# Compact halves of q and v placed by ScalarE, and alternating output halves in token generation

### Which function is being tuned?

```python
K = exp(dtA[:, :, None] * t)                        # 64 x 64 x 1024
h = 2.0 * einsum('chn,hnl->chl', Cc, K).real        # token generation
h = concatenate([h, embedding(x_txt)], axis=1)
# attention(_layernorm(h)), per token, among its 32 heads of 32:
q, k, v = (x @ w.T + b for w, b in ((wq, bq), (wk, bk), (wv, bv)))
scores = einsum('bshd,bstd->bsht', q, k) / sqrt(32)
h = h + einsum('bsht,bstd->bshd', softmax(scores), v)
x = _layernorm(h)
probs, sel = top_k(softmax(x @ gate_W.T), 2)
h = h + x @ W_base.T + 2.0 * experts(x, probs / sum(probs), sel)
```

### Which lines change?

ScalarE now rounds q (and v) into a compact f16 buffer d_hi with one instruction over 128 partitions (high_q, high_v); VectorE makes the compact low half from it with one subtraction over 128 partitions (low_q, low_v), in place over the front of the f32 values; and ScalarE copies both halves into diag with four instructions of 32 partitions each (place). VectorE's eight diagonal subtractions of a step go; low_q stands behind the bias of k, low_v behind the low half of x1T. Before it overwrites kvT VectorE waits for the placement of v's low half. In tokgen the two loops are exchanged, so that consecutive products write output partitions 0 to 63 and 64 to 127 in turn. Some small buffers share memory to make room for d_hi.

```diff
@@ -74,10 +74,9 @@
         ident = const_sb[:, NM + NE:NM + NE + P]
         ident16 = sb("ident16", [P, P], F16)
         biasT = sb("biasT", [P, 3, 32], F32)
+        d_hi = sb("d_hi", [P, D], F16)
         idx_all = sb("idx_all", [P, NIT], U32)
...
@@ -92,11 +91,12 @@
         rs1 = sb("rs1", [P, 2], F32)
         rs2 = sb("rs2", [P, 2], F32)
         smax = sb("smax", [P, 32], F32)
-        ssum = sb("ssum", [P, 32], F32)
-        srec = sb("srec", [P, 32], F32)
-        moe = sb("moe", [P, 96], F32)
+        ssum = smax
+        srec = ssum
+        moe = sb("moe", [P, 58], F32)
         midx = sb("midx", [P, 8], U32)
         hsf = sb("hsf", [P, NL], F32)
+        ssq, root = (hsf[:, 32 * i:32 * i + 32].rearrange("p (n k) -> p n k", n=4) for i in range(2))
         hs2 = sb("hs2", [P, 2, NL], F16)
         hsT = sb("hsT", [P, P], F16)
 
@@ -133,6 +133,7 @@
         x1T = view(D).bitcast(F16).rearrange("p (s k t) -> p s k t", s=2, k=KC)
         qT = view(D)
         kvT = view(D)
+        q_lo, v_lo = (x.bitcast(F16)[:, 0:D] for x in (qT, kvT))
 
         def stage(c, count=1):
 
@@ -495,24 +496,23 @@
 
             def evac(n, u):
 
+                dve.wait_ge(S["proj"], 6 * n + u + 1)
                 dst = (qT, kvT, kvT)[u // 2].rearrange("p (t b) -> p b t", b=32)[:, 16 * (u % 2):16 * (u % 2) + 16, :]
-                dve.wait_ge(S["proj"], 6 * n + u + 1)
                 v.transpose(dst, pj[u % 2][:, :].rearrange("p (b t) -> p b t", t=32)).then_inc(S["evac"], 1)
 
             def add_bias(n, w):
+                dve.wait_ge(S["evac"], 6 * n + 2 * w + 2)
                 t3 = (qT, kvT, kvT)[w].rearrange("p (t b) -> p t b", b=32)
-                dve.wait_ge(S["evac"], 6 * n + 2 * w + 2)
                 v.scalar_tensor_tensor(t3, t3, QKV_DOWN, biasT[:, w, :][:, None, :].broadcast_to([P, 32, 32]),
                                        ALU.mult, ALU.add).then_inc(S["biased"], 1)
 
-            def diag_lo(src, hi_sem, lo_sem, n, quadrants=range(G)):
-                for r in quadrants:
-                    q = slice(32 * r, 32 * r + 32)
-                    dve.wait_ge(S[hi_sem], G * n + r + 1)
-                    ins = v.tensor_tensor(diag[q, 1, :, q], src[q, :].rearrange("p (t b) -> p t b", b=32),
-                                          diag[q, 0, :, q], ALU.subtract)
-                if r == G - 1:
-                    ins.then_inc(S[lo_sem], 1)
+            def low_q(n):
+                dve.wait_ge(S["q_hi"], n + 1)
+                v.tensor_tensor(q_lo, qT, d_hi[:, :], ALU.subtract).then_inc(S["q_lo"], 1)
+
+            def low_v(n):
+                dve.wait_ge(S["v_hi"], n + 1)
+                v.tensor_tensor(v_lo, kvT, d_hi[:, :], ALU.subtract).then_inc(S["v_lo"], 1)
 
             def first_norm(n, slot, kind, q):
                 if kind == "tok":
@@ -616,6 +615,7 @@
             dve.wait_ge(S["scale"], 3)
             add_bias(0, 2)
             split_lo(1, x1T, "x1_hi", "x1_lo")
+            low_v(0)
             scale_weight("b")
 
             back = 1.0 / (X_SCALE * QKV_DOWN)
@@ -654,10 +654,8 @@
                 dve.wait_ge(S["ssum_d"], 2 * j + 2)
                 v.tensor_scalar(srec[:, :], ssum[:, :], P_SCALE, None, ALU.mult).then_inc(S["srec_d"], 1)
 
-                diag_lo(kvT, "dv_hi", "dv_lo", j, (0, 1))
                 if more:
                     evac(j + 1, 0)
-                diag_lo(kvT, "dv_hi", "dv_lo", j, (2, 3))
                 dve.wait_ge(S["pnorm"], j + 1)
                 v.transpose(pT, prob).then_inc(S["pT_d"], 1)
                 dve.wait_ge(S["p_hi"], j + 1)
@@ -668,9 +666,11 @@
                 if make:
                     first_norm(j + 2, (s + 2) % 3, kind, q)
                 if more:
+                    dve.wait_ge(S["dv_lo"], G * (j + 1))
                     for u in (2, 3):
                         evac(j + 1, u)
                     add_bias(j + 1, 1)
+                    low_q(j + 1)
 
                 dve.wait_ge(S["ctx_ps"], j + 1)
                 v.transpose(pT.rearrange("p (h d) -> p h d", d=32),
@@ -693,11 +693,12 @@
                     norm_apply(j + 2, (s + 2) % 3, mv1, rs1, "rstd1", "xn1")
                 split_lo(j, x2T, "x2_hi", "x2_lo")
                 if more:
-                    diag_lo(qT, "dq_hi", "dq_lo", j + 1)
                     evac(j + 1, 5)
                     add_bias(j + 1, 2)
                 if make:
                     split_lo(j + 2, x1T, "x1_hi", "x1_lo")
+                if more:
+                    low_v(j + 1)
 
                 lg, e8, p8, t8 = (moe[:, 8 * k:8 * k + 8] for k in range(4))
                 w0, w1 = moe[:, 32:40], moe[:, 40:48]
@@ -783,11 +784,37 @@
                     act.wait_ge(S["proj"], before)
                 a.activation(xT[:, 0, :, :].rearrange("p k t -> p (k t)"), ps_t[:, :], ACT.Copy).then_inc(S[done], 1)
 
-            def diag_hi(src, done):
-                for r in range(G):
+            def high_q(n):
+                act.wait_ge(S["biased"], 3 * n + 1)
+                a.activation(d_hi[:, :], qT, ACT.Copy).then_inc(S["q_hi"], 1)
+
+            def high_v(n):
+                act.wait_ge(S["biased"], 3 * n + 3)
+                a.activation(d_hi[:, :], kvT, ACT.Copy).then_inc(S["v_hi"], 1)
+
+            def place(part, src, done, quadrants):
+
+                for r in quadrants:
                     q = slice(32 * r, 32 * r + 32)
-                    a.activation(diag[q, 0, :, q], src[q, :].rearrange("p (t b) -> p t b", b=32), ACT.Copy)\
+                    a.activation(diag[q, part, :, q], src[q, :].rearrange("p (t b) -> p t b", b=32), ACT.Copy)\
                         .then_inc(S[done], 1)
+
+            def place_q_hi(n):
+                act.wait_ge(S["q_hi"], n + 1)
+                place(0, d_hi, "dq_hi", range(G))
+
+            def place_q_lo(n, quadrants):
+                act.wait_ge(S["q_lo"], n + 1)
+                place(1, q_lo, "dq_lo", quadrants)
+
+            def place_v_hi(n, quadrants):
+                act.wait_ge(S["scores"], n + 1)
+                act.wait_ge(S["v_hi"], n + 1)
+                place(0, d_hi, "dv_hi", quadrants)
+
+            def place_v_lo(n, quadrants):
+                act.wait_ge(S["v_lo"], n + 1)
+                place(1, v_lo, "dv_lo", quadrants)
 
 
             sum_squares("q")
...
             def step(i, s, last):
                 j = 3 * i + s
                 more = not (last and s == 2)
                 make = s == 0 or not last
+                place_v_hi(j, (0, 1))
                 act.wait_ge(S["ssub"], j + 1)
                 a.activation(prob, prob, ACT.Exp, scale=fac[:, 3:4]).then_inc(S["sexp"], 1)
-                act.wait_ge(S["scores"], j + 1)
-                act.wait_ge(S["biased"], 3 * j + 3)
-                diag_hi(kvT, "dv_hi")
+                place_v_hi(j, (2, 3))
                 if make and s != 1:
                     h_evac(2 * i + 1 + s // 2, (s + 2) % 3, j)
+                place_v_lo(j, (0,))
                 act.wait_ge(S["pT_d"], j + 1)
                 a.activation(pT2[:, 0, :], pT, ACT.Copy).then_inc(S["p_hi"], 1)
-                if more:
+                place_v_lo(j, (1, 2, 3))
+                if more:
+                    high_q(j + 1)
                     act.wait_ge(S["biased"], 3 * j + 5)
                     a.activation(kT2[:, 0, :], kvT, ACT.Copy).then_inc(S["k_hi"], 1)
+                if more:
+                    act.wait_ge(S["ctx_ps"], j + 1)
+                    place_q_hi(j + 1)
+                    place_q_lo(j + 1, (0, 1))
                 hi_of(j, x2T, "x2t_ps", "x2_hi")
                 if more:
-                    act.wait_ge(S["ctx_ps"], j + 1)
-                    act.wait_ge(S["biased"], 3 * j + 4)
-                    diag_hi(qT, "dq_hi")
+                    place_q_lo(j + 1, (2, 3))
                 if make:
                     hi_of(j + 2, x1T, "x1t_ps", "x1_hi", 6 * j + 12)
+                if more:
+                    high_v(j + 1)
                 act.wait_ge(S["lg"], j + 1)
                 a.activation(moe[:, 8:16], moe[:, 0:8], ACT.Exp, bias=moe[:, 48:49], accum_out=moe[:, 49:50])\
                     .then_inc(S["gexp"], 1)
@@ -862,8 +897,8 @@
             def tokgen(q):
 
                 pe.wait_ge(S["sv_done"], q + 1)
-                for r in range(2):
-                    for i4 in range(NI):
+                for i4 in range(NI):
+                    for r in range(2):
                         ins = t.matmul(ps_t[64 * r:64 * r + 64, 256 * i4:256 * i4 + 256],
                                        s_mat[:, (r * NI + i4) * NCH:(r * NI + i4 + 1) * NCH],
                                        v_mat[:, 256 * r:256 * r + 256], start=True, stop=True)
@@ -914,7 +949,8 @@
                 more = not (last and s == 2)
                 make = s == 0 or not last
 
-                pe.wait_ge(S["dq_lo"], j + 1)
+                pe.wait_ge(S["dq_hi"], G * (j + 1))
+                pe.wait_ge(S["dq_lo"], G * (j + 1))
                 pe.wait_ge(S["k_lo"], j + 1)
```

(19 more changed lines are left out.)

### Where does the old version spend its time?

One profiled execution on the slowest core, in us unless ns is written; L12 is line 12 of the kernel. 1 busy time (PEld: TensorE's weight loads), 2 busy tenths in 40 slices (PEclk: granted clock), 3 DMA queues, 4 the chain that ended last, 5 costly groups with the idle time before them and its releaser, 6 DMA issues.

```text
span 2823.4 us, 50067 instructions
## 1 busy us (share of the span) xinstructions
PE 2538.1 (90%) x21104; PEld 1333.3 (47%) x21104; DVE 2233.1 (79%) x2820; ACT 798.2 (28%) x903; POOL 612.6 (22%) x485
## 2 busy tenths in 40 slices
PE   1469999999999999999999999999999999999995
PEld 0135545445544545454454545554454554445553
DVE  6878888787878878787887778878777887878775
ACT  4632323222222222232323222222223232222321
POOL 3331312222122222212222131222213122221200
PEclk9789999999999999999999999999999999999997
DMA  4200000000000000000000000000000000000000
GB/s 200 99 4 19 19 19 11 19 19 9 19 19 19 11 9 26 12 19 19 19 11 9 26 11 19 11 19 19 9 27 11 19 11 19 19 9 19 16 9 16
DMA packets 20933, 63.42 MB, mean 22 GB/s; under 512 B 2817, under 2 KB 11137, under 8 KB 19585
## 3 DMA queue, kind: packets, MB, share of 16 engines
q1 hardware_dynamic: 18432, 51.89, 4.9%
q0 software_dynamic: 2304, 8.39, 0.9%
HBM read 32.75 MB, written 27.53 MB: 21 GB/s over the span
## 4 chain that ended last, share of the span: by engine, by line
DVE 42%; PE 36%; issue 14%; ACT 7%; POOL 1%; DVEq 0%; DMA 0%; POOLq 0%; ACTq 0%
PE pj L881 23%; DVE area L512 17%; DVE area L500 5%; PE ps_s L924 4%; PE ps_c L941 4%; DVE area L493 2%; DVE area L662 2%; DVE area L649 2%; DVE smax L647 2%; DVE ssum L651 2%; ACT area L824 2%; PE ps_t L875 2%; ACT area L784 2%; ACT area L831 2%; PE pj L980 1%
## 5 line engine op out<-in xcount | busy, mean ns | idle before, releaser
L881 PE MATMUL pj<-area 128*128 128x512 f16 x9216 | 2051.6, 381 | 122.7 <-DVE area L500 91.7
L881 PEld LDWEIGHTS pj<-area 128*128 128x128 f16 x9216 | 886.0, 98 | 1194.4 <-DVE area L500 110.1
L512 DVE TENSOR_TENSOR area<-area 32x1024 f16<-32x1024 f32 x384 | 592.9, 1544 | 4.7
L336 POOL TENSOR_TENSOR area<-area,srec 128x1024 f32<-128x1024 f32 x48 | 135.3, 2819 | 1324.5 <-DVE srec L655 1324.5
L789 ACT ACTIVATE area<-area 32x1024 f16<-32x1024 f32 x384 | 403.1, 1050 | 7.0
L500 DVE STREAM_TRANSPOSE area<-pj 128x512 f32<-128x512 f32 x288 | 307.0, 1067 | 86.0 <-PE pj L881 83.6
L293 POOL TENSOR_SCALAR rs<-mv 128x1 f32<-128x1 f32 x96 | 53.5, 557 | 742.1 <-DVE mv L484 742.0
L784 ACT ACTIVATE area<-ps_t 128x1024 f16<-128x1024 f32 x96 | 98.2, 1023 | 348.4 <-PE ps_t L875 347.3
L834 ACT ACTIVATE area<-area 128x1024 f16<-128x1024 f32 x47 | 49.7, 1057 | 499.3 <-DVE area L505 499.3
L505 DVE SCALAR_TENSOR_TENSOR area<-area,biasT 128x1024 f32<-128x1024 f32 x144 | 177.1, 1230 | 5.2
L924 PE MATMUL ps_s<-area 128*128 128x32 f16 x4608 | 124.0, 178 | 37.7 <-issue 37.7
(11 more groups left out here) (147 smaller groups left out, 1795.4 us busy)
## 6 DMA issues: line engine op xcount, KB each, us to landing
out_rows<-area SPq DMA_DIRECT2D x48, 512.0 KB, 2.7
area<-in_wq SPq DMA_DIRECT2D x2, 2048.0 KB, 12.6
area<-in_wk SPq DMA_DIRECT2D x2, 2048.0 KB, 21.9
area<-in_wv SPq DMA_DIRECT2D x2, 2048.0 KB, 30.9
area<-in_craw SPq DMA_DIRECT2D x32, 128.0 KB, 2.1
area<-in_wb SPq DMA_DIRECT2D x2, 2048.0 KB, 10.2
power_tables<-area SPq DMA_DIRECT2D x1, 2304.0 KB, 6.9
area<-power_tables SPq DMA_DIRECT2D x32, 72.0 KB, 2.0
```

Of the source, the lines that this page charges most:

```text
L336: g.tensor_tensor(out=p3, in0=p3, in1=srec[:, :, None].broadcast_to([P, 32, 32]), op=ALU.mult)\
L512: ins = v.tensor_tensor(diag[q, 1, :, q], src[q, :].rearrange("p (t b) -> p t b", b=32), diag[q, 0, :, q], ALU.subtract)
L881: ins = t.matmul(dst, xT[:, x, k, :], w[:, k, y, HALF * half:HALF * (half + 1)], start=(k == 0 and a == 0), stop=(stop and k == KC - 1 and ...
```

### What were the times without the change?

| quantity | before |
|---|---|
| time, median of 3 | 2820.21 us (2819.73 to 2824.07) |
| span of the profiled execution | 2823.4 us |
| mean granted TensorE clock | 0.974 |
| TensorE (PE) busy | 2538.1 us, 90% |
| VectorE (DVE) busy | 2233.1 us, 79% |
| ScalarE (ACT) busy | 798.2 us, 28% |
| GpSimd (POOL) busy | 612.6 us, 22% |

### What did the forecast say?

The prediction took TensorE to bound the kernel, with two recurring waits on VectorE. Its terms summed as 2820 - 86 - 25 + 50 - 15 = 2744 us, range 2712 to 2780.

### Faster or slower?

| quantity | before | after |
|---|---|---|
| time, median of 4 | 2820.72 us | 2720.18 us (2715.97 to 2723.95) |
| span of the profiled execution | 2823.4 us | 2718.6 us |
| mean granted TensorE clock | 0.974 | 0.974 |
| PE busy | 2538.1 us, 90% | 2490.6 us, 92% |
| DVE busy | 2233.1 us, 79% | 1764.6 us, 65% |

What follows compares the result with a forecast made beforehand.

Steps and rivals of the forecast that it cites:

- The two waits that should go: TensorE's waits on VectorE: about 86 us of the evac wait before projection units and 25 us for expert weights go.
- ScalarE's added 10.5 us a step: Eight placements of about 1.05 us and two roundings a step, all placed in the idle time of ScalarE, 28% busy.
- The strongest way to slower: Late ScalarE placements of v's low half delay k's evacs; context waits about 2 us more a step, giving about 2840 us.
- The new wait from q's compact subtraction: Between k's bias and the context transpose: TensorE's transposes wait 1.17 less 0.1 us, 47 times, plus 50 us.
- q's subtractions off VectorE: Full-width subtractions replace diagonal ones, VectorE sheds about 10 us a step; expert weights come some 2 us earlier, saving 25 us.
- Token generation: 32 calls of 2.86 us on the path, 92 us; 15 us off if products overlap, between nothing and 46.

### Why was the prediction right in direction and size, and which terms were off?

The forecast was 2744 us, 2712 to 2780, with faster at 0.90. The kernel took 2720.18 us against 2820.72: faster, inside the range, with a gain of 100 us where 76 were forecast.

**Main cause.** TensorE waited for VectorE, because VectorE's program had v's low-half subtractions ahead of the transposes that empty the projection buffers. TensorE's wait for these transposes fell from 91.7 us to 12.6 us. It is the order of VectorE's program that counts, and not how many instructions it holds: with all eight subtractions left on VectorE, and only v's four moved behind the second emptying transpose, the kernel before took 2730.75 us, 89 us less, and that wait was 9.6 us. The compact halves and the copies on ScalarE are one way to get v's subtractions out of the way, and not the only one. The rows of the kernel before, in a step without token generation:

```profile
1067.32 4.06 DVE L512 TENSOR_TENSOR area<-area 32x1024 f16<-32x1024 f32 x2
1071.39 1.05 DVE L500 STREAM_TRANSPOSE area<-pj 128x512 f32<-128x512 f32 x1
1072.48 2.45 DVE L512 TENSOR_TENSOR area<-area 32x1024 f16<-32x1024 f32 x2
...
1078.47 1.03 DVE L500 STREAM_TRANSPOSE area<-pj 128x512 f32<-128x512 f32 x1
```

The first transpose (L500) stands behind two subtractions (L512) of 4.06 us together, the second behind all four, 6.51 us, and TensorE waited 0.28 us for the first and 1.70 us for the second. A part of these 6.5 us is not work but slowing by GpSimd, as the last section shows: four subtractions take 4.90 us elsewhere. Moving them removed the queueing and the slowing at once (VectorE's time for all eight fell by 2.6 us a step), and no run separates the two.

**The two waits that should go.** The forecast took off 86 us of TensorE's wait for the transposes that empty the projection buffers, and the 25 us of its wait for the expert weights. This was right in mechanism: the first fell by 79 us, the second by all of its 25 us. The forecast had no term for the restart of the stream behind each wait, and it shows: in the step without token generation the base products and the small transpose behind them are 0.70 us closer than before, where the wait was 0.54 us. At 0.17 us each, 62 fewer breaks of the first kind and 47 of the second, less 47 new ones at about 0.10 us, make an estimated 14 us that no wait row showed.

**ScalarE's added 10.5 us a step lie in its idle time.** Right. The 768 copies took 1052 and 1054 ns each, ScalarE went from 28% to 48% busy, and TensorE's only wait for it is a single one of 13.2 us, in the last step, where no projections of a next tile stand between the scores and the context; the kernel before stood 15.7 us at that place. The strongest way to slower that the forecast named, v's low half placed so late that VectorE is held back, did not happen: in the new kernel's step without token generation the last of these copies ended at 1036.1, and VectorE's next transpose waited for TensorE until 1038.57.

```profile
1032.92 3.21 ACT L799 ACTIVATE area<-area 32x1024 f16<-32x1024 f16 x3
...
1038.57 1.07 DVE L501 STREAM_TRANSPOSE area<-pj 128x512 f32<-128x512 f32 x1 [0.42 <-PE pj L916]
```

**The new wait from q's compact subtraction.** The forecast added 50 us for it, ahead of the transposes of the normalised tile. This was right in place and close in size: those waits rose by 43 us. The subtraction stands between k's bias and the transpose of the context, and the rows after show it there:

```profile
1044.87 1.23 DVE L506 SCALAR_TENSOR_TENSOR area<-area,biasT 128x1024 f32<-128x1024 f32 x1
...
1046.01 1.22 DVE L511 TENSOR_TENSOR area<-area,d_hi 128x1024 f16<-128x1024 f32 x1
...
1047.15 1.24 DVE L676 STREAM_TRANSPOSE area<-ps_c 128x1024 f32<-128x1024 f32 x1
```

The transposes of the normalised tile, which waited for nothing before, now wait 0.90 to 0.99 us a step. With this subtraction moved behind the low half of the base layer's input, and its placements on ScalarE behind the expert gate's exponential, the kernel took 2667.35 us, 53 us less; about 5 us of this came from token generation at a higher granted clock behind the loop head (70.9 us in all instead of 76.3). So the change as made gives back a third of the 153 us that it could win, by the place of one instruction.

**q's subtractions off VectorE.** They stood ahead of the expert gate, and the forecast had the expert weights early enough with them gone, which is what the profile shows. With q laid in as before and v compact the kernel took 2765.51 us, 45 us more than with both: with q's four subtractions and v's compact one all ahead of the gate, the wait for the expert weights became 83.1 us.

**Token generation.** The forecast took 15 us off for the exchanged loops, and this is the term that was most mis-sized: the calls of the whole kernel took 105.6 us before and 76.3 after, 29 us less. A call, eight products of two instructions each, went from 2.86 to 1.95 us, and with the old loop order put back the new kernel took 2747.35 us, 27 us more. The forecast took about half of that, as it left open whether products for different output halves overlap; they do, though not fully: the call became 1.47 times as fast, not twice. It also priced the calls before at 92 us, from 2.86 us each, where the 13 that the profile shows behind the loop head took 3.62 us on the mean at a lower granted clock. The Trainium skill states in "TensorE: Matmul & The Clock Gate", Part 3, that narrow products placed in different column groups of the array run at the same time, and gives 2.38 times for three tiles of 32 columns. This trace agrees in kind, with 1.47 times for two tiles of 64 columns in f32.

The same exchange without the rest made the kernel before slower, 2849.28 us: the wait that followed grew by just what the call had lost, from 1.77 to 2.68 us, the granted clock behind most of these waits was 0.50 where it had been 1.00, and in the step read the 24 products there took 6.71 us instead of 5.35. The forecast counted the call's saving as if it stood by itself, and it counts only because the waits behind it went in the same change. With v's subtractions merely reordered the exchange gave 11 us, to 2719.4 us, as VectorE was again late by 0.61 us in the steps that had become shorter. That kernel equals the changed one with two small edits.

In sum, by the two traces: TensorE idled 57 us less, which is 79 us and 25 us of waits gone, 43 us of new wait and 4 us more, on balance, at other places. It was busy 47.5 us less: 29 us in token generation and 17 us in the projection and base products, where the restarts lie. Together this is the 104.8 us between the two spans.

### What carries over to other kernels?

Before work is handed from a busy engine to an idle one, ask which of its instructions stand ahead of the release that the bounding engine waits for: moving four of them behind it alone was worth 89 us here, and the whole change 100. Look just as hard at where a new instruction is put, since the place of one of 1.2 us, on a stretch with no slack, cost 53 us. A saving ahead of a wait gives nothing, or less, until the wait is gone, so such edits are to be measured together with the one that removes the wait.

### What did the hardware show beside this?

**The clock can turn a saving into a loss.** In the kernel before, the granted clock stayed at 1.00 behind TensorE's waits of 1.77 us for VectorE. With only the loops of token generation exchanged the wait was 2.68 us, and behind the one read the clock was 0.50 in the next 1.7 us and 0.73 in the 2 us after that, at 1.36 us lost on 24 products. It fell behind 16 of the 19 waits of 2.17 to 2.68 us in that kernel's loop, and behind none of the shorter ones. The same is to be seen behind the loop head, where TensorE stands still for 2.6 to 3.3 us with nothing to wait for in the profile: in each of the eight kernels of this case the clock fell to 0.50 behind at least 12 of the 13 such stops. Where it fell differs. In the pass shown the 96 small products of the scores ran at 0.50 and took 2.72 us instead of 2.56, and the call of token generation behind them had nearly the full clock and took 2.88 us; in other passes the call ran at down to 0.64 of the clock and took up to 4.39 us.

```profile
1000.90:1003.70 2.80, 0.00 (x0) 0.02 (x1) 0.93 (x2) 0.00 (x0) 0.00 (x0) 0.88 0.30 126
1003.70:1006.00 2.30, 2.29 (x86) 2.30 (x87) 0.00 (x0) 0.00 (x0) 0.00 (x0) 0.50 0.21 82
```

These are windows of the kernel before: its length, then busy time and instructions of PE, PEld, DVE, ACT and POOL, the granted clock, the DMA share and GB/s.

**VectorE and GpSimd slow each other.** GpSimd's product of the softmax took 2819 ns before, with v's subtractions beside it on VectorE, and 1912 ns after; with the subtractions only moved elsewhere it took 1911 ns as well. The product in the step whose subtractions stand under the main cause above:

```profile
1067.49 2.81 POOL L336 TENSOR_TENSOR area<-area,srec 128x1024 f32<-128x1024 f32 x1 [27.04 <-DVE srec L655]
```

Two subtractions took 4.06 us beside it, from 1067.32, and the next two 2.45 us without it. The Trainium skill states in "SBUF — State Buffer", "Who interferes with whom", that a VectorE instruction with two SBUF inputs contends with a GpSimd instruction that reads SBUF; these rows agree. It also means that the mean of 1544 ns for a subtraction in the kernel before was no price of the work: with v's four moved away from the product the mean of all 384 was 1217 ns.
